# One program for cross-attention, its output projection and the network of a decoder layer

## The chip, the core and the metric

The kernel runs on one core of a Trainium2 chip. The core has TensorE (PE; weights are loaded by PEld), VectorE (DVE), ScalarE (ACT), GpSimd (POOL) and SyncE (SP), which here issues every DMA. The metric is the device time of one execution in microseconds; the time of a kernel is the median of its runs.

## What is computed

One layer of a decoder: four batches of 512 rows of 512 numbers, everything in float32.

```python
x = _layernorm(x + differential_attention(x))            # 16 heads, two score maps each
x = _layernorm(x + cross_attention(x, ctx_1024))
x = _layernorm(x + network(x))

# cross_attention, 16 heads of 32:
q = _ln((x @ Wq + bq).reshape(b, s1, H, HD), qn_w, qn_b)
k, v       # of the first 496 rows of the context, k normalised by head
k_dca, v_dca     # of its last 16 rows, with other weights
ctx = softmax(q k^T / sqrt(32)) v + softmax(q k_dca^T / sqrt(32)) v_dca
return ctx @ Wo + bo

# network, weights are integers minus 128, times a scale for each output:
return qlinear(silu(qlinear(x, gate)) * qlinear(x, up), down)   # 512 -> 1408 -> 512
```

Products in float32 accuracy are made of rounded parts: a number is the sum of a high part and a low part, and a product is the sum of three matmuls (high x high, high x low, low x high). A rounded integer weight of the network has no low part, so there two matmuls do; the kernel finds out at run time which case it has.

## The kernel before

It is four programs, each behind a barrier, called in `build` (L2165): `front` (L230: projections and self-attention, then the projections of cross-attention), `attention` (L1312), `cross_output` (L1810) and `ffn` (L1923). The first is not touched. Data goes from one to the next through HBM.

`attention` works on 16 groups, each of four heads of one batch, over all 512 queries and 512 keys (496 and 16). A group takes four steps, one for each 128 keys. Its work:

- SP gathers the stacked parts of queries and keys (L1495, six DMAs of 256 KB a group, into four slots) and writes four rows of negated maxima under the queries (`bias`, L1504).
- TensorE makes 16 plain scores a group (L1549, one matmul each, in two banks `ps_s`), only for the maxima. VectorE reduces each to its two maxima (L1695 over 496 keys, L1697 over 16). The 32 columns of maxima are turned (L1555), split into two parts (L1707, L1710) and become the rows that SP writes.
- TensorE makes the scores again, keys down and shifted by the maxima (L1571, two pairs a step); ScalarE takes the exponentials (L1656, 1024 columns).
- TensorE multiplies by the values, a set of four matmuls, one for each head, for every step, and one more for the last 16 keys; it sums by the same kind of set in three parts (L1604): the last step's keys with a mask, the three others, which GpSimd has added up (L1679, four adds a group), and the last 16 keys. ScalarE takes Ln and Exp of each sum (L1632, L1636), VectorE multiplies each result (L1727, L1730) and adds the two (L1740), and SP stores the group's result.

The order on TensorE is fixed by hand: `LEAD` (L1427) makes 26 entries of the score stream ahead of the first step, `SHARE` spreads 17 an iteration over the steps. The setup (constants, L1393 to L1400) is a block of its own, and the loop around runs once.

`cross_output` loads and splits its weights (`split_weights`, L116), then loads and splits all results, projects them, adds the residual and the bias, and normalises (L1900, L1806). `ffn` loads the integer weights and splits them (L157, L180) with a sum of squares of the low parts on TensorE (L192), finds the flag (L1952 to L1959), loads the normalised rows, turns them (L2134) and runs 44 chunks of 128 hidden columns: two times eight matmuls up, and eight down for the chunk ahead (L112 for all of them). VectorE makes hidden rows and their low part (L2086, L2091), ScalarE the activation and the high part (L2027, L2032), GpSimd the residual (L2044).

Of the kernel before, what the change touches and what calls it, by code (L numbers as in the profile page):

```python
# [35 lines left out]
P = 128  # L36
# [19 lines left out]
DMA = 16  # L56
LN_AND_EXP = "natural_log_exp_and_others"
SBUF_START = 16512

# [1252 lines left out]
def attention(nc, t, scratch, kind):  # L1312

    cross = kind == "cross"
    NHB = H // G if cross else 2 * H // G
    NH = UNROLLED * NHB
    RW = HW if cross else HD
    SCALE = float(RW) ** -0.5
    BIAS = 96
    ROWS = BIAS + (4 if cross else 2)  # L1330
    NK = MAIN if cross else S
    NM = 2 * 16 if cross else 16
    STEPS = NH * TT
    SLOTS, PB = 4, 4
    with ExitStack() as ctx:
        sb = lambda n, shape, dt=F32: ctx.enter_context(nc.sbuf_tensor(f"{kind}_{n}", shape, dt))
        q_stack = sb("q_stack", [P, SLOTS, 4, S], F32R)
        k_stack = sb("k_stack", [P, SLOTS, 4, S], F32R)
        probs = sb("probs", [P, PB, 4, S])
        partial = sb("partial", [P, 2, 4, S])  # L1340
        NV = TT + cross
        v = sb("v", [P, UNROLLED, NV, E])
        ones = sb("ones", [P, HW])
        ident = sb("ident", [P, P])
        head_mean = sb("head_mean", [P, P])
        key_rows = sb("key_rows", [P, S])
        neg_max = sb("neg_max", [P, 2, NM])
        m_hi, m_lo = sb("m_hi", [P, 2, P]), sb("m_lo", [P, 2, P])
        log_sum = sb("log_sum", [P, S])
        inv_sum = sb("inv_sum", [P, S])  # L1350
        first = sb("first", [P, S])
        out = sb("out", [P, 2, S])
        lam = sb("lam", [P, 4, HD])
        lam_sums = sb("lam_sums", [P, 2])
        lam_work = sb("lam_work", [P, 3, HD])
        neg_lam = sb("neg_lam", [P, 1])
        gamma = sb("gamma", [P, 2])
        diff = sb("diff", [P, 2, S])
        mean_sq = sb("mean_sq", [P, 2, S])
        ps_s = [ctx.enter_context(nc.psum_tensor(f"{kind}_ps_s{n}", [P, S], F32)) for n in range(2)]  # L1360
        ps_t = [ctx.enter_context(nc.psum_tensor(f"{kind}_ps_t{n}", [P, 2 * S], F32)) for n in range(2)]
        ps_o = ctx.enter_context(nc.psum_tensor(f"{kind}_ps_o", [P, S], F32))
        ps_l = ctx.enter_context(nc.psum_tensor(f"{kind}_ps_l", [P, S], F32))

        if cross:
            last_keys = sb("last_keys", [P, 2, HW])
            masks = sb("masks", [P, 2])


        sem = lambda n: ctx.enter_context(nc.semaphore(f"{kind}_{n}"))  # L1370
        const_in, const_set, lam_in, lam_done = sem("const_in"), sem("const_set"), sem("lam_in"), sem("lam_done")
        with nc.Block() as block:
            @block.sync
            def _(sp):
                sp.dma_start(ident[:, :], t["ident"]).then_inc(const_in, DMA)
                sp.dma_start(head_mean[:, :], t["head_mean"]).then_inc(const_in, DMA)
                if cross:
                    sp.dma_start(key_rows[BIAS:BIAS + 4, :], t["key_rows"]).then_inc(const_in, DMA)
                    sp.dma_start(masks[:, :], t["masks"]).then_inc(const_in, DMA)
                if not cross:  # L1380
                    for n, name in enumerate(("lambda_q1", "lambda_k1", "lambda_q2", "lambda_k2")):
                        sp.dma_start(lam[:, n, :], t[name].partition_broadcast(P)).then_inc(lam_in, DMA)
# [40 lines left out]

        LEAD = 6 * TT + (2 if cross else 4)  # L1427


# [487 lines left out]

def ffn(nc, t, scratch):  # L1923
# [314 lines left out]
```

## Time and profile before

| | us |
|---|---|
| median of 3 runs | 1636.02 (1633.31 to 1637.28) |
| the profiled execution, its own time | 1637.92 |
| its span | 1636.3 |
| TensorE busy (matmuls) | 1398.1, 85% |
| VectorE busy | 1039.6, 64% |
| ScalarE busy | 785.7, 48% |
| GpSimd busy | 629.3, 38% |
| mean granted TensorE clock | 0.922 |

The profile is one execution. Busy times say how long an engine had an instruction under way; a busy TensorE is not TensorE at its peak, as matmuls overlap. The granted clock is a share of 2.4 GHz; it has two levels, 1.0 and 0.5 (1.2 GHz), so 0.9 over a stretch is a fifth of it at the lower one. A row of the timeline is start, duration, engine, line, operation, output and input, and in brackets the idle time of the engine before it and what ended that.

### The profile page before, as it was taken

The numbers are of one execution on the slowest core, as the hardware profiler recorded it, in microseconds if no ns is written. First come the engines' busy times: TensorE is split into PE (matmuls) and PEld (weight loads), VectorE is DVE, ScalarE is ACT, GpSimd is POOL, SyncE is SP. The second block draws the span as 40 slices with busy tenths as digits, with TensorE's granted clock in tenths as the row PEclk, the third lists the DMA queues.
The fourth block names the chain that finished last, engine by engine and source line by source line (L and its number), as shares of the span: only waits on it lengthen the run. The fifth ranks groups of instructions, "written<-read, shape, count | busy, mean of one in ns | idle before, by whom it ended". The sixth has DMA issues, their size and how long they took to land. (4 is left out here: it accounts for less than half of the span.)

```text
span 1636.3 us, 20740 instructions
## 1 busy us (share of the span) xinstructions
PE 1398.1 (85%) x7023; PEld 801.8 (49%) x7023; DVE 1039.6 (64%) x1840; ACT 785.7 (48%) x1052; POOL 629.3 (38%) x310
## 2 busy tenths in 40 slices
PE   8989988888888888989973699999995847999996
PEld 6767333333333332667752233333331635888885
DVE  7756677777877775467552577777773864343443
ACT  4221566666666667467743054454445324232332
POOL 4223577777776567022111054444444600011011
PEclk9999799999999999999987598999998876999998
DMA  7563122222221221455332933333301654001101
GB/s 273 193 206 117 40 67 74 79 82 77 79 72 54 66 79 40 149 193 213 122 148 71 267 80 92 92 93 92 92 15 62 229 202 148 1 15 38 52 1 52
DMA packets 91313, 168.32 MB, mean 103 GB/s; under 512 B 15685, under 2 KB 18501, under 8 KB 90697
## 3 DMA queue, kind: packets, MB, share of 16 engines
q1 hardware_dynamic: 91208, 166.98, 32.0%
q8 instruction: 60, 0.98, 0.2%
q14 instruction: 45, 0.36, 0.1%
HBM read 104.00 MB, written 61.87 MB: 101 GB/s over the span
## 5 line engine op out<-in xcount | busy, mean ns | idle before, releaser
L1163 DVE TENSOR_REDUCE self_neg_max<-self_ps_s 128x1 f32<-128x512 f32 x512 | 322.9, 683 | 114.0 <-PE self_ps_s L703 114.0
L923 ACT ACTIVATE self_probs<-self_ps_t 128x1024 f32<-128x1024 f32 x256 | 248.6, 1022 | 108.3 <-PE self_ps_t L726 105.5
L1695 DVE TENSOR_REDUCE cross_neg_max<-cross_ps_s 128x1 f32<-128x496 f32 x256 | 171.2, 669 | 87.3 <-PE cross_ps_s L1549 85.3
L1066 POOL TENSOR_TENSOR self_partial<-self_probs 128x1024 f32<-128x1024 f32 x64 | 156.8, 2469 | 158.4 <-ACT self_probs L923 158.4
L703 PE MATMUL self_ps_s<-self_k_stack,self_q_stack 48*128 48x512 f32 x512 | 175.8, 444 | 38.7 <-DVE self_neg_max L1163 31.6
L1656 ACT ACTIVATE cross_probs<-cross_ps_t 128x1024 f32<-128x1024 f32 x128 | 125.4, 1022 | 147.6 <-PE cross_ps_t L1571 147.4
L1549 PE MATMUL cross_ps_s<-cross_k_stack,cross_q_stack 96*128 96x512 f32 x256 | 129.1, 514 | 55.9 <-DMA cross_k_stack<-scratch_ck 30.0
L751 PE MATMUL self_ps_o<-self_probs,self_v 128*32 128x512 f32 x1024 | 139.7, 618 | 24.3 <-DVE self_first L1193 12.6
L1066 POOL TENSOR_TENSOR self_partial<-self_partial,self_probs 128x1024 f32<-128x1024 f32 x64 | 157.3, 2481 | 2.7 <-ACT self_probs L923 1.5
L1679 POOL TENSOR_TENSOR cross_partial<-cross_probs 128x1024 f32<-128x1024 f32 x32 | 75.7, 2388 | 214.6 <-ACT cross_probs L1656 214.6
L1549 PEld LDWEIGHTS cross_ps_s<-cross_k_stack,cross_q_stack 96*128 96x128 f32 x256 | 54.0, 212 | 174.9 <-DVE cross_neg_max L1697 135.2
L2044 POOL TENSOR_TENSOR f_x<-f_scaled,f_x 128x512 f32<-128x512 f32 x16 | 20.1, 1287 | 307.9 <-DVE f_scaled L2057 307.8
L112 PE MATMUL ps_h<-f_y_hi,w_hi 128*128 128x512 f32 x352 | 138.0, 392 | 0.5 <-DVE f_y_lo L2065 0.5
L703 PEld LDWEIGHTS self_ps_s<-self_k_stack,self_q_stack 48*128 48x128 f32 x512 | 76.7, 191 | 125.3 <-DVE self_neg_max L1163 114.7
L112 PE MATMUL ps_h<-f_y_lo,w_hi 128*128 128x512 f32 x352 | 137.5, 391 | 0.0
L726 PE MATMUL self_ps_t<-self_q_stack,self_k_stack 50*128 50x512 f32 x512 | 128.8, 453 | 0.4 <-ACT self_probs L923 0.3
L1080 POOL TENSOR_TENSOR m_parts<-m_centred,m_parts 128x512 fp32r<-128x512 f32 x32 | 42.4, 1324 | 186.7 <-DVE m_parts L1185 186.7
L726 PEld LDWEIGHTS self_ps_t<-self_q_stack,self_k_stack 50*128 50x128 f32 x512 | 58.7, 191 | 89.4 <-issue 55.0
L2086 DVE SCALAR_TENSOR_TENSOR f_hidden<-ps_h,f_s_up,f_silu 128x512 f32<-128x512 f32 x44 | 33.0, 750 | 109.4 <-PE ps_h L112 109.3
L1571 PE MATMUL cross_ps_t<-cross_q_stack,cross_k_stack 100*128 100x512 f32 x256 | 89.1, 436 | 6.5 <-DMA cross_q_stack<-cross_m_lo 6.5
L1604 PE MATMUL cross_ps_o<-cross_probs,cross_v 128*32 128x512 f32 x640 | 84.7, 603 | 1.3 <-DVE cross_diff L1730 1.0
L1679 POOL TENSOR_TENSOR cross_partial<-cross_partial,cross_probs 128x1024 f32<-128x1024 f32 x32 | 76.3, 2407 | 0.0
(278 smaller groups left out, 2702.3 us busy)
## 6 DMA issues: line engine op xcount, KB each, us to landing
self_q_stack<-scratch_q SPq DMA_DIRECT2D x192, 64.0 KB, 2.2
self_k_stack<-scratch_k SPq DMA_DIRECT2D x192, 64.0 KB, 2.2
cross_q_stack<-scratch_cq SPq DMA_DIRECT2D x48, 256.0 KB, 4.0
cross_k_stack<-scratch_ck SPq DMA_DIRECT2D x48, 256.0 KB, 6.0
scratch_q<-parts SPq DMA_DIRECT2D x8, 1024.0 KB, 4.0
scratch_k<-parts SPq DMA_DIRECT2D x8, 1024.0 KB, 4.0
scratch_ck<-m_parts SPq DMA_DIRECT2D x16, 512.0 KB, 2.7
scratch_cq<-m_parts SPq DMA_DIRECT2D x16, 512.0 KB, 2.7
```

What stands on the lines that cost most here:

```text
L112: mm = pe.matmul(out, stationary[i], moving[j], start=first and n == 0, stop=last and n == len(terms) - 1)
L703: pe.matmul(bank[:, :], q_stack[rows, h % SLOTS, pair, n * P:(n + 1) * P], k_stack[rows, h % SLOTS, pair, :], start=True, stop=True).then_ ...
L726: mm = pe.matmul(slot[:, g, :], k_stack[rows, h % SLOTS, pair, c * P:(c + 1) * P], q_stack[rows, h % SLOTS, pair, :], start=True, stop=True)
L751: mm = pe.matmul(ps_o[HW * u:HW * (u + 1), :], v[:, batch, c, head * HW:(head + 1) * HW], probs[:, (TT * h + c) % PB, u, :], start=c == 0, ...
L923: act.activation(probs[:, st % PB, 2 * pair:2 * pair + 2, :], slot[:, :, :], ACT.Exp, scale=SCALE).then_inc(turn_read, 1)
L1066: pool.tensor_tensor(total, former if c == 1 else total, probs[:, st % PB, heads, :], ALU.add).then_inc(added, 1)
L1163: dve.tensor_reduce(neg_max[:, h % 2, col:col + 1], bank[:, :], AX_X, ALU.max, negate=True).then_inc(scores_read, 1)
L1549: pe.matmul(bank[:, :], q_stack[0:BIAS, h % SLOTS, u, n * P:(n + 1) * P], k_stack[0:BIAS, h % SLOTS, u, :], start=True, stop=True).then_in ...
L1571: mm = pe.matmul(ps_t[pair][:, i * S:(i + 1) * S], k_stack[0:ROWS, h % SLOTS, 2 * pair + i, c * P:(c + 1) * P], q_stack[0:ROWS, h % SLOTS, ...
L1656: act.activation(probs[:, st % PB, 2 * pair:2 * pair + 2, :].rearrange("p u n -> p (u n)"), ps_t[pair][:, :], ACT.Exp, scale=SCALE).then_i ...
L1679: pool.tensor_tensor(total, former if c == 1 else total, probs[:, st % PB, 2 * pair:2 * pair + 2, :], ALU.add).then_inc(sems["added"], 1)
L1695: dve.tensor_reduce(neg_max[:, h % 2, col:col + 1], bank[:, 0:NK], AX_X, ALU.max, negate=True)
```

## The change

`attention`, `cross_output` and `ffn` go; `back` takes their place. It is one block with hand-placed buffers (reusing memory of finished parts) and one hand-made order, `plan`, that every engine runs through.

- In a group, all three parts of the sums stand together ("sum") in the second step of the next group, in one of the two banks of shifted scores; Ln and Exp take both sums at once. The two quotients (N1, N2) and the values of the last 16 keys (d) stand in the third step. The sum of the two results ("D") is GpSimd's.
- One reduction of a score gives 32 maxima of 16 keys; after the 16th score of a group a copy and a second reduction give the 32 columns. Scores have three banks and are made in pairs, 14 entries (26 scores and one turn) ahead.
- Gathers start with the program; only the first batch of values is loaded ahead of the first maxima rows, and values have two slots.
- During groups 1 to 13 the network's weights are loaded, rid of 128, stored, rounded in place, and their largest number found (all numbers up to 256 have no low part). The low parts are made from a second load by GpSimd after the projection; TensorE waits for them only if they are needed.
- The projection's weights and inputs are split in the last groups; its 16 tiles stand in halves in the last steps and behind them, the first turn for the network before the 15th tile. Rows of two batches stay in memory, two go through HBM.

```python
CROSS_STEPS = (("S", "T0", "T1", "S", "p", "S"),
               ("T0", "sum", "S", "D", "S", "p", "T1"),
               ("N1", "T0", "S", "N2", "d", "T1", "S", "p", "S"),
               ("T0", "T1", "S", "p"))
...
    SLOTS, PB, NS = 4, 4, 3
    LEAD = 14
    plan = [("S", key) for token in stream[:LEAD] for key in token]
    for st in range(STEPS + 2 * TT):
        h, c = divmod(st, TT)
        plan.append(("step", st))
        for token in CROSS_STEPS[c]:
            if token == "S":
                if taken < len(stream):
                    plan += [("S", key) for key in stream[taken]]
                    taken += 1
                elif st > STEPS - TT and placed < len(halves):
                    plan.append(("wo", *halves[placed]))
...
            elif token == "p":
                if 2 <= st < STEPS + 2:
                    plan.append(("p", *divmod(st - 2, TT)))
            elif 1 <= h <= NH:
                plan.append((token, h - 1))
    for i, half in halves[placed:]:
        if (i, half) == (TURN_AT, 0):
            plan.append(("turn",))
        plan.append(("wo", i, half))
...
    # SyncE
    gather(0)
    gather(1)
    load_v(0)
    gather(2)
    bias(0)
    gather(3)
    load_v(1)
    bias(1)
    for h in range(NH):
        if h + SLOTS < NH:
            gather(h + SLOTS)
        if h + 2 < NH:
            bias(h + 2)
        if 0 <= h - 1 < len(UP):
            load_up(h - 1)
        if 0 <= h - 1 < FC:
            load_peek(h - 1)
        if 0 <= h - 2 < FC:
            store_peek(h - 2)
        if 0 <= h - 3 < len(UP):
            store_up(h - 3)
        if h in (NHB + 1, 2 * NHB + 1):
            load_v(h // NHB + 1)
        if h:
            store(h - 1)
...
    # TensorE
    def sums(h):
        i = slot_at["sum", h]
        pe.wait_ge(slot_read, i - 1)
        exp_done(pe, TT * h + TT - 1, 1)
        last = probs[:, (TT * h + TT - 1) % PB]
        by_head(ps_t[i % 2][:, 0, :], lambda u: last_keys[:, 0, :], last, True, False, products_done)
        by_head(ps_t[i % 2][:, 1, :], lambda u: last_keys[:, 1, :], last, True, True, products_done)
        pe.wait_ge(added, 4 * (h + 1))
        by_head(ps_t[i % 2][:, 0, :], lambda u: ones[:, :], partial[:, h % 2], False, True, slot_ready)
...
    pe.wait_ge(output_read, 2 * NH)
    pe.wait_ge(up_done, len(UP))
    pe.wait_ge(flag_done, 1)
    lo_parts = pe.value_load(largest[0:1, 2:3].bitcast(I32))
    with pe.If(lo_parts != 0):
        pe.wait_ge(lo_done, len(UP) + FC)
        network(THREE, THREE)
    with pe.Else():
        network(STATIONARY_WHOLE, MOVING_WHOLE)
...
    # ScalarE
    act.activation(log_sum[:, :, :], ps_t[i % 2][:, :, :], ACT.Ln).then_inc(slot_read, 1)
    act.activation(inv_sum[:, :, :], log_sum[:, :, :], ACT.Exp, scale=-1.0).then_inc(inverse_done, 1)
...
    if c == 0 and 0 <= h - 3 < FC:
        numbers_down(h - 3)
    if c == 1 and 0 <= h - 5 < len(UP):
        upper_up(h - 5)
    if c == 2 and 0 <= h - 3 < len(UP):
        numbers_up(h - 3)
...
    # GpSimd
    pool.wait_ge(output_read, 2 * h + 2)
    pool.tensor_tensor(out[:, h % 2, :], first[:, :], second[:, :], ALU.add).then_inc(out_done, 1)
...
    for n in range(len(UP)):
        pool.wait_ge(up_done, n + 1)
        pool.wait_ge(lo_in[n // EC], DMA)
        pool.tensor_tensor(up_lo[:, n, :], up_again[:, n, :], up_hi[:, n, :].bitcast(F32), ALU.subtract
                           ).then_inc(lo_done, 1)
...
    # VectorE
    dve.tensor_reduce(minima[:, h % 2, col, :], tile[:, :].rearrange("p (g k) -> p g k", k=DCA), AX_X,
                      ALU.max, negate=True).then_inc(scores_read, 1)
    if col == 15:
        dve.tensor_copy(neg_max[:, h % 2, 16:32], minima[:, h % 2, :, SEGMENTS - 1])
        dve.tensor_reduce(neg_max[:, h % 2, 0:16], minima[:, h % 2, :, 0:SEGMENTS - 1], AX_X, ALU.min
                          ).then_inc(maxima_done, 1)
...
    if c == 3 and 0 <= h - 5 < len(UP):
        peak_up(h - 5)
    if c == 1 and 0 <= h - 3 < FC:
        peak_down(h - 3)
```

## Rows read from the trace of the kernel before

**Rows 1.** The busy time by stretch (busy us and instructions of each engine, clock, DMA).

```profile
888.20:932.58 44.38, 18.23 (x27) 7.20 (x27) 23.17 (x56) 1.28 (x1) 0.00 (x0) 0.50 0.84 241
932.58:1225.80 293.22, 270.31 (x1359) 108.11 (x1360) 218.33 (x526) 145.59 (x169) 131.63 (x56) 0.91 0.33 81
...
1258.30:1338.00 79.70, 48.80 (x192) 38.41 (x192) 57.17 (x86) 21.06 (x33) 25.40 (x16) 0.80 0.50 177
1338.00:1375.40 37.40, 20.74 (x149) 16.02 (x150) 22.04 (x23) 19.20 (x22) 0.00 (x0) 0.50 0.79 295
1375.40:1636.30 260.90, 246.98 (x1106) 203.91 (x1104) 102.89 (x167) 77.42 (x118) 20.14 (x16) 0.98 0.07 25
```

**Rows 2.** The timeline of the start of attention, all engines.

```profile
896.37 1.29 SPq L1495 DMA_DIRECT2D cross_q_stack<-scratch_cq  x3
...
904.89 1.22 PE L1549 MATMUL cross_ps_s<-cross_k_stack,cross_q_stack 96*128 96x512 f32 x2 [30.05 <-DMA cross_k_stack<-scratch_ck]
...
919.82 0.28 DVE L1710 TENSOR_TENSOR cross_m_lo<-cross_ps_s,cross_m_hi 32x128 fp32r<-32x128 f32 x1
...
922.00 0.59 SPq L1504 DMA_DIRECT2D cross_q_stack<-cross_m_lo  x1
...
932.58 1.22 PE L1571 MATMUL cross_ps_t<-cross_q_stack,cross_k_stack 100*128 100x512 f32 x2 [6.55 <-DMA cross_q_stack<-cross_m_lo]
```

**Rows 3.** The timeline of TensorE in one group.

```profile
1009.73 0.50 PE L1549 MATMUL cross_ps_s<-cross_k_stack,cross_q_stack 96*128 96x512 f32 x1 [1.55 <-DVE cross_neg_max L1697]
...
1016.16 0.49 PE L1549 MATMUL cross_ps_s<-cross_k_stack,cross_q_stack 96*128 96x512 f32 x1
1016.59 1.07 PE L1604 MATMUL cross_ps_o<-cross_probs,cross_v 128*32 128x512 f32 x8
1017.58 0.50 PE L1549 MATMUL cross_ps_s<-cross_k_stack,cross_q_stack 96*128 96x512 f32 x1
1017.91 0.64 PE L1571 MATMUL cross_ps_t<-cross_q_stack,cross_k_stack 100*128 100x512 f32 x2
...
1018.62 0.63 PE L1571 MATMUL cross_ps_t<-cross_q_stack,cross_k_stack 100*128 100x512 f32 x2
```

**Rows 4.** The timeline of TensorE behind the score stream.

```profile
1229.86 1.92 PE L1604 MATMUL cross_ps_o<-cross_probs,cross_v 128*32 128x512 f32 x16 [0.46 <-DVE cross_diff L1730]
```

**Rows 5.** The view of one line, for two lines of VectorE (min/median/max).

```profile
L1740 DVE TENSOR_TENSOR cross_out<-cross_diff,cross_first x16: 691/2518/2541, 963.7 to 1255.0; 128x512 f32<-128x512 f32 x16
...
L1141 DVE TENSOR_REDUCE self_lam_work<-w_raw x8: 679/686/686, 41.6 to 81.2; 128x16 f32<-128x512 f32 x8
```

**Rows 6.** The busy time by stretch, for three short stretches.

```profile
41.00:82.00 41.00, 38.42 (x163) 31.31 (x162) 29.19 (x47) 9.84 (x15) 11.99 (x8) 0.96 0.51 193
...
1009.70:1014.00 4.30, 4.11 (x16) 1.56 (x16) 3.42 (x10) 1.94 (x2) 0.00 (x0) 0.78 1.04 223
1015.90:1027.00 11.10, 11.10 (x66) 4.59 (x63) 7.96 (x21) 6.40 (x9) 7.31 (x4) 1.00 0.08 28
```

**Rows 7.** The groups of instructions by line (busy us, mean ns of one).

```profile
L1656 ACT ACTIVATE cross_probs<-cross_ps_t 128x1024 f32<-128x1024 f32 x128 | 125.4, 1022 | 147.6 <-PE cross_ps_t L1571 147.4
...
L1679 POOL TENSOR_TENSOR cross_partial<-cross_probs 128x1024 f32<-128x1024 f32 x32 | 75.7, 2388 | 214.6 <-ACT cross_probs L1656 214.6
...
L2044 POOL TENSOR_TENSOR f_x<-f_scaled,f_x 128x512 f32<-128x512 f32 x16 | 20.1, 1287 | 307.9 <-DVE f_scaled L2057 307.8
```

**Rows 8.** The groups by line and shape, from 1338 to 1368 us.

```profile
L180 ACT ACTIVATE w_hi<-w_raw 128x1408 fp32r<-128x1408 int32 x8 | 11.0, 1377 | 12.7 <-DMA w_raw<-in_wg 11.4 <-DMA w_raw<-in_wu 1.3
```

**Rows 9.** The timeline of the start of the network.

```profile
1371.70 4.09 PE L2134 MATMUL ps_h<-f_ident,f_x 128*128 128x128 f32 x16 [6.19 <-issue]
...
1381.77 0.69 DVE L2091 TENSOR_TENSOR f_h_lo<-f_hidden,f_h_hi 128x512 fp32r<-128x512 f32 x1 [0.77 <-ACT f_h_hi L2032]
...
1383.68 0.39 PE L112 MATMUL ps_y<-w_hi,f_h_hi 128*128 128x512 f32 x1
```

**Rows 10.** The DMA issues from 888 to 960 us (KB each, median us to landing).

```profile
cross_q_stack<-cross_m_lo SPq DMA_DIRECT2D x5, 8.0 KB, 1.9
```

More of the change, by code:

```diff
@@ L58 @@
 SBUF_START = 16512
+WHOLE = 256.0
 def loop_over_batch(nc, ctx, names, build, batches):
@@ new lines, in load_down @@
+                def load_down(part):
+                    if part == 0:
+                        sp.wait_ge(x2_done, 2 * TT)
+                        product(sp, "d", NH - NHB - 1)
+                    else:
+                        product(sp, "d", NH - 1)
+                    a, b = ((0, 5), (5, FC))[part]
+                    for n in range(2):
+                        sp.wait_ge(peek_out[n], DMA * ((FC + 1 - n) // 2))
+                    sp.dma_start(down_raw[:, a:b, :], scratch["down"][a:b].rearrange("c p e -> p c e")
+                                 ).then_inc(down_in[part], DMA)
@@ new lines, in _ @@
+                    if h == NH - SLOTS + 2:
+                        load_o(1)
+                load_o(2)
+                load_z(2)
+                for k in range(EC - 1):
+                    load_o_last(k)
+                store(NH - 1)
+                load_z(3)
+                load_o_last(EC - 1)
+                load_down(1)
+                load_down(0)
+                stored(NH - 2)
+                sp.dma_start(s_down[:, :], t["sd"].partition_broadcast(P)).then_inc(scales_in, DMA)
+                sp.dma_start(s_up[:, :, :], t["s_up"]).then_inc(scales_in, DMA)
@@ new lines, in shifted, with by_head, values @@
+                    mm.then_inc(slot_ready, 1)
+                def by_head(out, weights, moving, start, stop, done):
+                    for u in range(4):
+                        mm = pe.matmul(out[HW * u:HW * (u + 1), :], weights(u), moving[:, u, :], start=start, stop=stop)
+                    mm.then_inc(done, 1)
+                def values(h, c):
+                    exp_done(pe, TT * h + c, 1)
+                    batch, hb = divmod(h, NHB)
+                    if c == 0:
+                        if hb == 0:
+                            pe.wait_ge(v_in[batch % 2], DMA * (batch // 2 + 1))
+                        if h:
+                            pe.wait_ge(output_read, 2 * h)
+                    by_head(ps_o, lambda u: v[:, batch % 2, c, (4 * hb + u) * HW:(4 * hb + u + 1) * HW],
+                            probs[:, (TT * h + c) % PB], c == 0, c == TT - 1, products_done)
@@ L2152, in network @@
                     down(len(chunks) - 1, down_terms)
-                lo_parts = pe.value_load(largest[0:1, 1:2].bitcast(I32))
+                for key in plan:
+                    if key[0] == "S":
+                        scores(key[1])
+                    elif key[0] == "T":
+                        shifted(*key[1:])
+                    elif key[0] == "p":
+                        values(*key[1:])
+                    elif key[0] == "sum":
+                        sums(key[1])
+                    elif key[0] == "d":
+                        others(key[1])
+                    elif key[0] == "wo":
+                        projection(*key[1:])
+                    elif key[0] == "turn":
+                        pe.wait_ge(slot_read, NSLOTS)
+                        turn(0)
+                pe.wait_ge(output_read, 2 * NH)
+                pe.wait_ge(up_done, len(UP))
+                pe.wait_ge(flag_done, 1)
+                lo_parts = pe.value_load(largest[0:1, 2:3].bitcast(I32))
                 with pe.If(lo_parts != 0):
+                    pe.wait_ge(lo_done, len(UP) + FC)
                     network(THREE, THREE)
```

1353 lines of the change are left out of this document (684 added, 669 removed).

## The prediction, made before the change was run

> **What bounds the kernel now.** First the table of stretches [rows 1]: six stretches after the unchanged first program, with busy time, clock and DMA share. Attention from its first shifted scores (932.58) to the end of its score stream (1225.80) is TensorE's: busy 270.31 of 293.22 us at a mean clock of 0.91. The stretches before 932.58, from 1258.30 to 1338 (output projection) and from 1338 to 1375.40 (splitting the network's weights) leave TensorE at 18.23 of 44.38, 48.80 of 79.70 and 20.74 of 37.40: setup, loads and barriers. The last stretch, 260.90 us, is the network with TensorE all but full.
>
> Then the timeline at the start [rows 2]: gathers are issued from 896.37, scores start at 904.89, the second part of the first maxima is done at 919.82, yet the first shifted scores start at 932.58, released by the DMA that carries that row. SP had issued three gathers (1.57 MB each) and all four batches of values (1.31 MB each) ahead of it, 9.96 MB on one queue. The stretch moved 241 GB/s x 44.38 us = 10.7 MB, all after 896.37, that is 295 GB/s; 9.96 MB at that rate take 33.8 us, 930.2. So the start waits for bytes.
>
> Then TensorE within a group (one group is four heads) [rows 3]. Start to start at full clock: pair of shifted scores and one score 0.71 us for three matmuls, 0.237 each; a score ahead of a set of four products 0.43, so 0.19 for entering; the set 0.99; the score behind it 0.33, 0.09 too much. Two sets in a row are busy 1.92 where one is 1.07 [rows 3, 4], so a further set costs 0.86. An isolated set costs 0.99 + 0.19 + 0.09 = 1.27. A group before has eight isolated sets and 32 score matmuls: 8 x 1.27 + 32 x 0.237 = 17.7 us. The group in fact takes 20.3: the stream behind the lead has 246 entries at 17 a group, 14.47 groups in 293.22 us. The difference is 2.6: at clock 0.91 18% of the time is at the lower level (1.2 GHz) and half of that, 1.8 us, is lost; the rest is the wait of 1.55 us that opens the group [rows 3]. This wait ends with VectorE's score reduction, which queued behind the sum of the two results. That sum took 2.52 us where its shortest took 0.69 [rows 5]. After the wait the granted clock is 0.78 for 4.3 us, then 1.00 for eleven [rows 6].
>
> **The change part by part, against the profiled execution** (span 1636.30, its own time 1637.92, 1.9 above the median 1636.02).
>
> Start. The setup block and its barrier go; gathers start at about 888.8 instead of 896.37, so scores at 888.8 + 8.5 = 897.3 [rows 2]. Values of one batch instead of four stand ahead of the first maxima row: 6.03 MB, 20.4 us at 295 GB/s, through by 909.4, so the bytes no longer decide. Now the chain does: 18 scores at 0.69 [rows 5], the two gathering steps of the maxima (estimate 0.85, the segmented reduction of 0.686 [rows 5] and a small copy), the turning and splitting (0.6) and 0.4 of first latency: 911.5; four issues in 2.5 us [rows 2] and 1.9 to land [rows 10]: 916. The reduction in 32 segments I take at 0.686, the row of one in 16 segments [rows 5]; at 0.8 the start would come 2 us later. First shifted scores at 916: 16.6 us gained. If the queue is still full then, it is up to 925.
>
> A group. The two reductions per score become one of 0.686; one gathering reduction and copy are added; the sum of results moves to GpSimd (1.29 [rows 7]); Ln and Exp of the two sums become one of 1024 columns each, about the 1.02 of an exponential [rows 7]. VectorE: 16 x 0.686 + 0.85 + 0.6 + two quotients at 0.69 (the shortest instruction of this size with two tensors [rows 5]) = 13.8. ScalarE: 8 x 1.02 [rows 7] + 2.04 = 10.2. GpSimd: 4 x 2.39 + 1.29 = 10.9. TensorE: the three sums now stand together, so five isolated sets and one block of three: 6 x 1.27 + 2 x 0.86 = 9.34, plus 32 x 0.237 = 7.58 and a transpose of 0.1: 17.0. TensorE is the longest, and the 2.52 us that made it wait is no longer in VectorE's queue, so I take the full clock. 17.0 is the floor.
>
> What a group must carry besides, in groups 3 to 13, is the network's weights: on ScalarE two passes of 1.38 [rows 8] and one of 512 columns, 0.5 by its size, 13.5 in all, still under 17; on VectorE maxima of 1408 (0.686 x 1408 / 512 = 1.9) and of 512 columns, 16.4 in all in groups 5 to 12. This is near TensorE's 17.0, and the long one stands ahead of a pair of scores: 0.7 us each in 8 groups, 5.6; none if the third score buffer covers it, 1.9 each (15) if it doesn't at all. On SP's queue: 1.44 MB of up weights, 0.52 of down weights, beside 1.83 of gather and results. Gathers move 223 GB/s at a DMA share of 1.04 [rows 6], weights 295 at 0.79 [rows 1]: 8.2 + 1.96 / 373 GB/s = 5.3, 13.5 us of a group of 17. They fit, and the maxima row, asked for some 9 us ahead of its use, stands behind a gather and what is left of the weights. I take nothing for this, 2 us for two groups that load values, and 3 us a group as the bad end.
>
> GpSimd beside VectorE: the 0.69 us sum that took 2.52 ran under an add of 2.39 [rows 5, 7], so an instruction with two SBUF operands waits for GpSimd. No row shows an SBUF reduction beside an add: its price is from 0 to one add, 2.39, 35 times (one a group, 8 and 11 over the weights), up to 84 us of VectorE's time, of which what lies over TensorE's 17 us would show. I take 0, because the eight segmented reductions from SBUF took 679 to 686 ns [rows 5] in a stretch in which GpSimd works 11.99 of 41 us [rows 6].
> The Trainium skill (SBUF — State Buffer, Who interferes with whom) says that a VectorE instruction with two SBUF inputs is blocked by GpSimd's reads and a reduction on trn2 never is; the rows of the sum agree with the first half, and by the second the price is 0 too. It speaks against the change in the network, where the low parts move to GpSimd beside VectorE's two-operand subtraction.
>
> TensorE's work after 916, all at full clock: 256 shifted matmuls 60.7; 230 scores after a lead of 26 (as before: 14 entries) 54.5; 16 x 9.34 of sets 149.4; transposes 1.5; projection 192 x 0.237 45.5; the first turn 3 (estimate: the 4.09 us of [rows 9] ran partly at the lower clock). Sum 314.6. Stalls: 5.6 for the maxima, 2 for values, 3 for the handover (the last group's chain of sums, inverse, quotients, store, load and split is about 24 us beside 30 us of projection for the first twelve tiles), 2 for a clock that starts low: 13. End of the projection: 916 + 327.6 = 1243.6. Before it was 1338, and the weights until 1375.4: those 37.4 us now lie beside attention, and cost what is listed above.
>
> Network. Reading the flag and branching was hidden under a load before: TensorE stood 6.19 us between [rows 9], the upper bound; I take 5 with the clock's fall, 0 at best. From its first product 260.9 as before [rows 1]. Added: low parts on GpSimd, eight of 1408 columns (1.29 x 1408 / 512 = 3.5 us). VectorE's low part of the hidden rows ends at 1382.46, the products that need it start at 1383.68 [rows 9]: 1.2 us of cover. Behind an operation of 3.5 it waits 1.75 on average, 0.74 over the cover in the mean of all positions, in 5 chunks: 4, and 1 for the last batch's norm: 5. If VectorE never waits 0, at worst 11. Total 1243.6 + 5 + 260.9 + 5 = 1514.5, with the 1.6 around the span 1516.1, against the median 1.9 less: **1514 us**, 122 less.
>
> **The rivals.**
> - The clock still falls in every group (another gap, as TensorE waiting for GpSimd's adds inside the sums). For: it fell in each group at one gap of 1.55. Against: that gap's cause leaves the queue. The old 2.6 us x 16 = 42: 1556.
> - The DMA queue holds the maxima rows. For: this is how the start lost its time, and the share comes to 0.8. 3 us x 11 groups: 1547.
> - GpSimd's loop becomes the bound. The result sum stands in its queue ahead of three adds, which the next sums need, which the next result needs: 1.29 + 7.17 + 0.99 + 2.04 + 0.69 + 0.99 + 0.69 = 13.9 without waits, with two pairs of scores ahead on VectorE (2.7) and a copy blocked once (2.4) 19.0. Over 17.5, the group that the sum above comes to with its stalls, that is 1.5 x 16: 1538.
> - The work doesn't overlap at the end as meant: the 24 us chain lies bare: 1538.
> - Slower than before: TensorE's clock stays at the lower level. 314.6 us of work double; the 122 us are lost once 39% of it runs at half; all of it gives 1829. For: 0.78 after a gap. Against: 1.00 for eleven us in the same group.
> - Better: no stalls (13), branch and low parts free (10): 1491; with isolated sets 0.1 cheaper in all 96 places, 1481.
>
> **How the numbers follow.** Forecast (1496 to 1531) 0.50; clock 0.14; DMA queue 0.12; GpSimd's loop 0.12; no overlap 0.06; better 0.04; slower 0.02. The range has to reach over 1556 with the forecast's own error and to 1482 at the low end: 1482 to 1563, which leaves out the slow case, half of the better one and sums of two rivals. A measurement of this kernel can tell about 0.3%, 5 us, from no change; only the last rival and a broken overlap with others come there: faster 0.97, same 0.01, slower 0.02.
>
> **What would show it.** First shifted scores at about 916 after the start at 888; group spacing near 17.5 us with a granted clock at 1.00; VectorE idle in every group, its quotients not behind a two-operand sum; the projection's last product at about 1244 and the network's first within 5 us; the low parts of the hidden rows longer than 0.69 only in the first ten chunks. Wrong if: a group takes over 19 us (then look whether the sums wait for GpSimd's adds, or the shifted scores for a maxima row), the clock in attention is under 0.95, or the projection's tiles 12 to 15 wait for the last group's result.

## The result, and the profile after

| | before | after |
|---|---|---|
| median of the runs, us | 1634.69 (4 runs, 1633.31 to 1637.28) | 1507.85 (4 runs, 1503.03 to 1513.61) |
| ratio, 95% interval | | 0.9224 (0.9185 to 0.9262) |
| profiled execution: own time, span, us | 1637.92, 1636.30 | 1503.03, 1501.2 |
| mean granted clock of TensorE | 0.922 | 0.957 |

The predicted 1514 is 6 us above the median. The busy time by stretch of the kernel after (us; busy us and instructions of TensorE, its weight loads, VectorE, ScalarE, GpSimd; granted clock; DMA share; GB/s) answers to [rows 1]:

```profile
882.20:909.32 27.12, 17.22 (x29) 8.11 (x29) 21.97 (x39) 1.28 (x1) 0.00 (x0) 0.50 0.94 239
909.32:997.31 87.99, 87.82 (x481) 40.12 (x481) 69.04 (x119) 55.71 (x57) 52.76 (x25) 0.93 0.66 174
997.31:1134.58 137.27, 133.64 (x777) 56.92 (x778) 118.07 (x192) 99.40 (x102) 86.55 (x41) 1.00 0.80 223
1134.58:1158.70 24.12, 20.82 (x99) 8.56 (x99) 18.69 (x27) 12.01 (x14) 12.03 (x6) 0.79 0.32 111
1158.70:1173.95 15.25, 13.39 (x83) 4.07 (x82) 11.29 (x10) 11.67 (x15) 10.60 (x6) 1.00 0.50 174
1173.95:1197.61 23.66, 23.66 (x129) 13.03 (x130) 16.22 (x19) 9.06 (x12) 19.92 (x12) 1.00 0.29 96
1197.61:1242.00 44.39, 38.30 (x170) 28.36 (x170) 35.08 (x57) 15.43 (x31) 15.37 (x11) 0.96 0.39 128
1242.00:1501.20 259.20, 246.24 (x1104) 203.19 (x1104) 114.92 (x174) 79.73 (x120) 62.57 (x35) 0.99 0.18 67
```

882.20 is the second program's first instruction, 909.32 its first shifted scores, the next bounds are starts of logarithms of a group's sums, and the network's products start at 1242.18. Of the 135.1 us between the two spans, 6.0 lie ahead of 882.20, in code that the change leaves alone. The start went from 44.38 us to 27.12 (17.3), first shifted scores to the network's first product from 442.8 (932.58 to 1375.40) to 332.9 (110), the network from 260.9 to 259.0 (1.9). The logarithms stand 16.45 to 16.48 us apart in the first four intervals (65.86 us of TensorE in 65.86, clock 1.00), 17.13 to 17.19 in the next eight, which carry a maximum over 1408 columns, then once 24.12.

TensorE inside one of the first groups, by its timeline, answers to [rows 3, 4]:

```profile
948.56 1.07 PE L1748 MATMUL cross_ps_o<-cross_probs,cross_v 128*32 128x512 f32 x8
949.55 1.19 PE L1742 MATMUL cross_ps_t<-cross_q_stack,cross_k_stack 100*128 100x512 f32 x4
950.58 0.62 PE L1720 MATMUL cross_ps_s<-cross_k_stack,cross_q_stack 96*128 96x512 f32 x2
951.13 1.07 PE L1748 MATMUL cross_ps_o<-cross_probs,cross_v 128*32 128x512 f32 x8
...
961.53 1.92 PE L1748 MATMUL cross_ps_t<-cross_probs,cross_last_keys 128*32 128x512 f32 x16
963.27 1.04 PE L1748 MATMUL cross_ps_t<-cross_partial,cross_ones 128*32 128x512 f32 x8
964.24 0.73 PE L1720 MATMUL cross_ps_s<-cross_k_stack,cross_q_stack 96*128 96x512 f32 x2
```

A set takes 0.99 and no wait stands in the group. Two score matmuls ahead of a set take 0.55, 0.08 over 2 x 0.237; four behind a set 1.03, again 0.08 over. An isolated set so costs 1.15, where the prediction had 1.27.

The group of 24.12 us, in the timeline of all engines, opens and closes with ScalarE's logarithm:

```profile
1134.58 1.02 ACT L1907 ACTIVATE cross_log_sum<-cross_ps_t 128x1024 f32<-128x1024 f32 x1 [1.72 <-PE cross_ps_t L1748]
...
1142.79 3.94 DVE L2135 TENSOR_TENSOR o_w_lo<-o_w_raw,o_w_hi 128x512 fp32r<-128x512 f32 x2
...
1143.37 5.57 POOL L2035 TENSOR_TENSOR cross_partial<-cross_partial,cross_probs 128x1024 f32<-128x1024 f32 x2
...
1147.38 0.79 PE L1720 MATMUL cross_ps_s<-cross_k_stack,cross_q_stack 96*128 96x512 f32 x1 [2.86 <-DVE cross_minima L2104]
...
1147.85 2.24 DVE L2135 TENSOR_TENSOR o_w_lo<-o_w_raw,o_w_hi 128x512 fp32r<-128x512 f32 x2
...
1158.70 1.02 ACT L1907 ACTIVATE cross_log_sum<-cross_ps_t 128x1024 f32<-128x1024 f32 x1 [2.24 <-PE cross_ps_t L1748]
```

The low parts of the projection's weights, alone 0.68 each, lie under GpSimd's adds, stand in VectorE's queue ahead of score reductions, and TensorE waits 2.86 us for the next reduction; the granted clock of the group is 0.79. The projection shows the same pair of engines:

```profile
1204.96 1.30 POOL L2042 TENSOR_TENSOR cross_out<-cross_first,cross_second 128x512 f32<-128x512 f32 x1 [5.11 <-DVE cross_second L2130]
...
1206.21 5.54 POOL L2049 TENSOR_TENSOR o_z<-o_z,o_bo 128x512 f32<-128x512 f32 x4
...
1206.34 5.70 DVE L2171 TENSOR_SCALAR f_x<-f_x,o_moments,o_rstd 128x512 f32<-128x512 f32 x4
...
1212.78 0.47 PE L113 MATMUL cross_ps_s<-o_w_hi,o_hi 128*128 128x512 f32 x1 [3.02 <-DVE o_lo L2140]
...
1216.31 0.47 PE L113 MATMUL cross_ps_s<-o_w_hi,o_hi 128*128 128x512 f32 x1 [1.90 <-DVE o_lo L2140]
...
1218.00 0.76 PE L113 MATMUL cross_ps_s<-o_w_hi,o_hi 128*128 128x512 f32 x1 [0.75 <-DVE o_lo L2140]
```

GpSimd idles 5.11 us for the last sum of results, then adds the bias of the third batch just as VectorE norms the second: four instructions take 5.70 us where a later batch's four take 1.90. What they hold up reaches TensorE as waits of 3.02, 1.90 and 0.75. Last, branch and network:

```profile
1242.18 0.47 PE L113 MATMUL cross_ps_t<-f_y_hi,f_up_hi 128*128 128x512 f32 x1 [0.26 <-issue]
...
1273.04 3.59 DVE L2272 TENSOR_TENSOR f_h_lo<-f_hidden,f_h_hi 128x512 fp32r<-128x512 f32 x1 [0.77 <-ACT f_h_hi L2016]
...
1276.78 0.47 PE L113 MATMUL cross_ps_s<-f_down_hi,f_h_hi 128*128 128x512 f32 x1
```

At the branch TensorE stands 0.26 us, where it stood 6.19 [rows 9]. The longest low part of the hidden rows, 3.59, ends at 1276.63, 0.15 ahead of the products that wait for it.

### The profile page after: what moved, and what is told of

Read it like the earlier page. It is cut to its first block and busy times, and to the rows that moved or that the text cites. A ratio compares the mean times of both kernels' runs of the same rounds, so it can differ in the third digit from the quotient of the medians.

```text
span 1501.2 us, 20030 instructions
## 1 busy us (share of the span) xinstructions
PE 1346.6 (90%) x6891; PEld 781.5 (52%) x6891; DVE 1011.1 (67%) x1603; ACT 786.3 (52%) x1036; POOL 691.3 (46%) x345
## 5 line engine op out<-in xcount | busy, mean ns | idle before, releaser
L2104 DVE TENSOR_REDUCE cross_minima<-cross_ps_s 128x32 f32<-128x512 f32 x256 | 162.5, 683 | 43.1 <-PE cross_ps_s L1720 40.4
L113 PE MATMUL cross_ps_t<-f_y_hi,f_up_hi 128*128 128x512 f32 x352 | 137.4, 390 | 0.8 <-DVE f_y_lo L2178 0.5
L113 PE MATMUL cross_ps_t<-f_y_lo,f_up_hi 128*128 128x512 f32 x352 | 137.0, 389 | 0.0
L1720 PE MATMUL cross_ps_s<-cross_k_stack,cross_q_stack 96*128 96x512 f32 x256 | 100.8, 480 | 29.5 <-DMA cross_k_stack<-scratch_ck 22.4
L1720 PEld LDWEIGHTS cross_ps_s<-cross_k_stack,cross_q_stack 96*128 96x128 f32 x256 | 49.2, 207 | 95.8 <-DVE cross_minima L2104 48.2
L2268 DVE SCALAR_TENSOR_TENSOR f_hidden<-cross_ps_t,f_s_up,f_silu 128x512 f32<-128x512 f32 x44 | 33.0, 750 | 96.5 <-PE cross_ps_t L113 94.8
L1742 PE MATMUL cross_ps_t<-cross_q_stack,cross_k_stack 100*128 100x512 f32 x256 | 80.2, 426 | 0.2 <-ACT cross_probs L1899 0.2
```

The lines of the kernel that those rows point to most:

```text
L113: mm = pe.matmul(out, stationary[i], moving[j], start=first and n == 0, stop=last and n == len(terms) - 1)
L1720: pe.matmul(tile[:, :], q_stack[0:STACK, h % SLOTS, u, n * P:(n + 1) * P], k_stack[0:STACK, h % SLOTS, u, :], start=True, stop=True).then_ ...
L2104: dve.tensor_reduce(minima[:, h % 2, col, :], tile[:, :].rearrange("p (g k) -> p g k", k=DCA), AX_X, ALU.max, negate=True).then_inc(scores ...
```

## The experiments

All edits are to the kernel after. The first program's length varies between executions (first score from 885.81 to 900.37 us), so effects of 3 to 10 us are read from the profile, as span less start of the first score; the medians stand beside them. The last two columns are one profiled execution a row. Up to the first logarithm, where the kernel after and runs 5 to 10 and 12 do the same work, the time from the first score still varies by 0.9 us (40.1 to 41.0), so less than 1 us in the last column counts as no effect.

| run | median us | ratio to before (95%) | span - first score | against after |
|---|---|---|---|---|
| after | 1507.85 | 0.9224 (0.9185 to 0.9262) | 1501.2 - 891.18 = 610.0 | |
| 1 sum on VectorE | 1504.53 | 0.9203 (0.9182 to 0.9225) | 1507.2 - 898.09 = 609.1 | -0.9 |
| 2 and two score buffers | 1532.29 | 0.9375 (0.9354 to 0.9396) | 1531.0 - 894.81 = 636.2 | +26.2 |
| 3 sums a step earlier | 1537.32 | 0.9422 (0.9395 to 0.9449) | 1529.9 - 885.81 = 644.1 | +34.1 |
| 4 more bytes ahead | 1517.26 | 0.9283 (0.9259 to 0.9307) | 1515.7 - 895.16 = 620.5 | +10.5 |
| 5 bias adds earlier | 1501.06 | 0.9170 (0.9146 to 0.9194) | 1501.1 - 897.97 = 603.1 | -6.9 |
| 6 weight splits later | 1507.45 | 0.9200 (0.9184 to 0.9217) | 1509.7 - 900.37 = 609.3 | -0.7 |
| 7 maxima in halves | 1501.25 | 0.9173 (0.9149 to 0.9196) | 1500.4 - 893.74 = 606.7 | -3.3 |
| 8 edits 5, 6 and 7 | 1492.98 | 0.9120 (0.9105 to 0.9134) | 1489.9 - 889.03 = 600.9 | -9.1 |
| 9 weights' low parts on GpSimd | 1503.24 | 0.9175 (0.9138 to 0.9213) | 1503.4 - 894.24 = 609.2 | -0.8 |
| 10 edits 5, 7 and 9 | 1497.01 | 0.9140 (0.9109 to 0.9172) | 1495.2 - 895.34 = 599.9 | -10.1 |
| 11 lead of 10 pairs | 1649.56 | 1.0053 (1.0002 to 1.0104) | 1648.5 - 892.69 = 755.8 | +145.8 |
| 12 edits of 10, a reduction for the copy | 1488.14 | 0.9079 (0.9040 to 0.9118) | 1485.8 - 893.22 = 592.6 | -17.4 |

**1 and 2, what took the wait out of a group.** The sum of a group's results goes back to VectorE, behind the second quotient; in run 2 the scores also use two of the three buffers.

```diff
-                    elif key[0] == "D":
-                        combine(key[1])
...
+                        if key[0] == "N2":
+                            combine(key[1])
...
-                    if i >= NS:
-                        pe.wait_ge(scores_read, i - NS + 1)
-                    tile = ps_s[i % NS]
+                    if i >= 2:
+                        pe.wait_ge(scores_read, i - 1)
+                    tile = ps_s[i % 2]
```

> The sum of a group's two results goes back from GpSimd to VectorE, behind the second quotient; three score buffers stay. Theory A (the sum in VectorE's queue was what made TensorE wait 1.55 us a group and the clock fall): groups go from 16.47 us to 19 to 20.3, the time to 1548 to 1569 us. Theory B (VectorE has 3.5 us of slack in a group and the third score buffer covers an instruction of 2.5): groups stay under 17.2, the time is 1508 to 1519 us.

> As the run before, and the scores use two of the three buffers, as they did before the change. Theory A (the sum alone makes the wait): the time of the run before, within 5 us. Theory B (the third buffer is what covers it): TensorE waits 1 to 1.6 us a group again and the clock falls with it, groups of 18 to 20.3, 1532 to 1569 us.

Run 1: groups of 16.93 to 16.97 and 17.80 to 17.85 us, 0.5 to 0.7 more than after. From the first logarithm to the last that is 271.6 instead of 266.2. From there to the network's first product it is 37.8 instead of 44.6, since GpSimd's bias adds no longer wait behind the last sum (the norm of the second batch takes 1.90 there). The two cancel: moving the sum to GpSimd is worth nothing in this change. Run 2: groups of 18.53 to 18.55, then 19.21. Its waits of TensorE from 960 to 1015 us (total, times, longest; after has one of 0.5 there):

```profile
PE cross_ps_s L1720 <- DVE cross_minima L2096: 2.0, 3, 0.7
PE cross_ps_s L1730 <- DVE cross_minima L2096: 1.7, 3, 0.6
```

The third score buffer is worth 18.55 - 16.97 = 1.6 us a group with the sum on VectorE, and the place of the sum 0.5 with three buffers. That is theory B. In both runs the sum takes about 1.3 us in a group (1.28 to 1.32), not the 2.52 of before [rows 5], and TensorE's wait of 0.7 in run 2 ends with the first score reduction behind it. So what 2.52 would cost with two buffers is not shown. And the clock that theory A of run 1 and theory B of run 2 connected with the wait did not fall: in run 2 it is 1.00 from 959.80 to 1015.40 and from 1034.60 to 1169.

**3, the sums' place.**

```diff
-CROSS_STEPS = (("S", "T0", "T1", "S", "p", "S"),
-               ("T0", "sum", "S", "D", "S", "p", "T1"),
+CROSS_STEPS = (("S", "T0", "T1", "sum", "S", "p", "S"),
+               ("T0", "S", "D", "S", "p", "T1"),
```

> The three sums of a group stand in its follower's first step, behind the two pairs of shifted scores, instead of the second step: about 2.9 us earlier. In the trace after, the last add of GpSimd ends at 1130.92 and the set that needs it starts at 1133.47, so it would then be asked for at about 1130.6. Theory A (the sums only wait for the adds): 0.3 to 1 us a group, 1513 to 1524 us. Theory B (every such gap lets the clock fall as the gap of 1.55 did before): 2 to 2.6 us a group, 1540 to 1550. Theory C (the place doesn't matter): 1508 within 5.

Groups of 18.5 to 21.1 us. Two waits in one of them, in TensorE's timeline:

```profile
966.01 0.27 PE L1730 MATMUL cross_ps_s<-cross_ident,cross_neg_max 128*32 128x128 f32 x1 [0.97 <-DVE cross_neg_max L2112]
...
978.35 1.07 PE L1748 MATMUL cross_ps_t<-cross_probs,cross_last_keys 128*32 128x512 f32 x8 [1.74 <-ACT cross_probs L1899]
```

The size is near that of theory B, the cause mostly that of neither: the sums wait for the last exponentials (four waits, 4.3 us from 925 to 1000 us), not for GpSimd's adds, and the transpose of the maxima waits for VectorE. The clock stayed at 1.00 over these four groups and six of the next eight. In the other two, the longest, it fell:

```profile
1038.90:1059.95 21.05, 18.66 (x98) 7.35 (x99) 14.57 (x24) 12.77 (x14) 10.66 (x5) 0.92 0.91 255
1079.51:1100.63 21.12, 18.77 (x98) 7.46 (x99) 14.58 (x24) 12.78 (x13) 10.65 (x5) 0.92 0.74 200
```

In the first, TensorE waits 0.98, 0.45 and 0.96, and the clock is 0.65 from 1056 to 1060 us, behind the last two. So theory B's fall of the clock happens, but in two groups of twelve. The place in the second step is worth 2 us or more a group, because by then the exponentials are done.

**4, bytes ahead of the first maxima row.**

```diff
                 gather(2)
-                bias(0)
                 gather(3)
                 load_v(1)
+                bias(0)
```

> The fourth gather and the second batch of values are issued ahead of the first maxima row: 8.9 MB ahead of it instead of 6.0. Theory A (the row waits for the bytes ahead of it in the queue): at 295 GB/s they are through 30.2 us after the first issue, so the first shifted scores come 32 to 35 us after the start of the second program instead of 27.1, and the time is 5 to 8 us longer: 1513 to 1516. Theory B (the chain of scores, reductions and the row's own transfer sets the start): 27 to 28 us, 1508.

```profile
910.03 0.59 SPq L1541 DMA_DIRECT2D cross_q_stack<-cross_m_lo  x1
...
923.92 2.08 PE L1742 MATMUL cross_ps_t<-cross_q_stack,cross_k_stack 100*128 100x512 f32 x4 [10.47 <-DMA cross_q_stack<-cross_m_lo]
```

Issued in time, the row lets TensorE go 13.9 us later. The first gather is issued at 886.33 in this run, so 8.9 MB take 37.6 us: 237 GB/s, where the same quotient before is 9.96 MB in 36.2 us, 275. The mechanism is theory A's, its size larger. With 6.0 MB ahead, as in the kernel after, the chain decides and the start takes 27.1 us. The margin is narrow: at 237 GB/s the 6.03 MB, issued from 882.56, are through at about 908.0 (an estimate), 1.3 us ahead of the first shifted scores, and the row's DMAs land after 3.3 us instead of 1.9 [rows 10].

**5, the bias adds of the third batch.**

```diff
                     elif key[0] == "D":
+                        if key[1] == NH - 1:
+                            for n in range(TT):
+                                residual_bias(2, n)
                         combine(key[1])
...
-                for batch in range(2, B):
-                    for n in range(TT):
-                        residual_bias(batch, n)
+                for n in range(TT):
+                    residual_bias(3, n)
```

> On GpSimd the bias adds of the third batch stand ahead of the last sum of results instead of behind it, where GpSimd idled 5.11 us. Theory A (in the projection TensorE's waits of 3.02, 1.90 and 0.75 us come from VectorE's norm and low parts, slowed by GpSimd's bias adds beside them): the norm of the second batch goes from 5.70 to about 1.9 us, the stretch from the last logarithm to the network's first product from 44.6 to 37 to 39, the time to 1499 to 1503. Theory B (the tail waits for the last results themselves, whatever GpSimd does): 43 to 45 us and 1508.

```profile
1202.13 9.99 POOL L2049 TENSOR_TENSOR o_z<-o_z,o_bo 128x512 f32<-128x512 f32 x8
...
1213.64 1.90 DVE L2173 TENSOR_SCALAR f_x<-f_x,o_moments,o_rstd 128x512 f32<-128x512 f32 x4
...
1219.01 0.47 PE L113 MATMUL cross_ps_s<-o_w_hi,o_hi 128*128 128x512 f32 x1 [0.58 <-DVE o_lo L2142]
```

As theory A said: the norm takes 1.90, the waits shrink to 0.58 and 0.34, and the stretch from the last logarithm (1204.91) to the network (1241.99) is 37.1 us.

**6 and 9, the long group.** Run 6 puts the splits of the projection's weights one step later; run 9 leaves them in place and moves their low parts to GpSimd. The first diff is run 6's, the second run 9's, on VectorE and then on GpSimd.

```diff
+    WO_AT = {4: (0, 1), 5: (2, 3)}
...
-                        for k in SPLIT_AT.get(key[1] - TT * (NH - 3), ()):
+                        for k in WO_AT.get(key[1] - TT * (NH - 3), ()):
```

```diff
-                        for k in SPLIT_AT.get(key[1] - TT * (NH - 3), ()):
-                            lower_wo(k)
...
+                        if key[1] == TT * (NH - 2):
+                            for k in range(EC):
+                                lower_wo(k)
```

> The four splits of the projection's weights stand one step later in ScalarE's and VectorE's queues (steps 56 and 57 instead of 55 and 56), where GpSimd is between its adds. Theory A (the group of 24.1 us comes from four low parts at 1.5 to 2 us each under GpSimd's adds, ahead of score reductions): each falls to 0.7 and the group to 17 to 19 us, the time to 1501 to 1503. Theory B (the group is long by something else: the load of the weights, the last gathers, GpSimd): 22 to 24 us, 1507.

> The four low parts of the projection's weights are made by GpSimd, in its idle stretch of some 7.6 us behind the adds of one group, instead of by VectorE. Theory A (their 1.5 to 2.3 us each in VectorE's queue, under GpSimd's adds, make the long group): that group goes from 24.1 (23.1 one step later) to 17 to 18 us, the time to 1500 to 1502. Theory B (the long group comes from something else that both runs share): 22 to 24 us, 1507.

Run 6: the group takes 23.11 us. VectorE runs ahead of the steps, and the later place is again under an add:

```profile
1153.24 4.71 POOL L2036 TENSOR_TENSOR cross_partial<-cross_partial,cross_probs 128x1024 f32<-128x1024 f32 x2
...
1154.57 4.53 DVE L2136 TENSOR_TENSOR o_w_lo<-o_w_raw,o_w_hi 128x512 fp32r<-128x512 f32 x2 [0.51 <-ACT o_w_hi L1933]
...
1159.75 0.80 PE L1721 MATMUL cross_ps_s<-cross_k_stack,cross_q_stack 96*128 96x512 f32 x1 [3.96 <-DVE cross_minima L2105]
```

So it missed the gap it was aimed at and tells nothing against theory A. Run 9: that group falls to 16.50, but the next goes from 15.25 to 21.24, and the sum of both from 39.4 to 37.7:

```profile
1151.64 4.98 POOL L2046 TENSOR_TENSOR o_w_lo<-o_w_raw,o_w_hi 128x512 fp32r<-128x512 f32 x4
1152.53 6.42 DVE L2119 COPY cross_neg_max<-cross_minima 128x16 f32<-128x16 f32 x1
...
1156.56 2.35 POOL L2035 TENSOR_TENSOR cross_partial<-cross_probs 128x1024 f32<-128x1024 f32 x1
...
1159.67 0.37 PE L1730 MATMUL cross_ps_s<-cross_ident,cross_neg_max 128*32 128x128 f32 x1 [5.08 <-DVE cross_neg_max L2120]
```

A copy of 16 columns, 0.17 us in every other group, waits until GpSimd's five instructions are through, and TensorE waits 5.08 for what follows it. Theory A's cause for the first group holds; the same contention came back at another instruction.

**7, 8 and 10, the long maxima, and edits together.** In run 7 each maximum over 1408 columns becomes two over 704, in two steps.

```diff
-                        if c == 3 and 0 <= h - 5 < len(UP):
-                            peak_up(h - 5)
+                        if c >= 2 and 0 <= h - 5 < len(UP):
+                            peak_up(h - 5, c - 2)
```

> Each maximum over 1408 columns of the up weights is made in two of 704 in two steps. Theory A (one instruction of 1.9 us outlasts what the third score buffer covers, one of 0.95 doesn't): the eight groups of 17.15 us go to 16.5, the time to 1502. Theory B (it is VectorE's whole work in a group that counts): 17.0 to 17.2, 1507.

> The three edits together (bias adds earlier, splits of the projection's weights later, maxima in halves). If each works as its theory A says and they don't meet: 1508 - 6.5 - 6 - 5.3 = 1490 us; if the theories B hold, 1506 to 1509.

> Maxima in halves, the third batch's bias adds ahead of the last sum, and the low parts of the projection's weights on GpSimd. The first two took 3.4 and 6.9 us off the time from the first score to the end; with 6 for the third the sum is 16: 1491. By theory B of the third, 1497.

Run 7's eight groups are mostly 16.82 to 16.86 instead of 17.15, between the two theories: 0.3 of the 0.7 us is the length of the one instruction, the rest stays. Run 8 gives 9.1 us, where its parts give 6.9 + 0.7 + 3.3 = 10.9; run 10 gives 10.1, the 6.9 + 3.3 of its first two. The weights on GpSimd add nothing, theory B's outcome, by the copy that run 9 shows.

**11, the lead.** `LEAD = 10` for `LEAD = 14`.

> Scores run 10 pairs ahead instead of 14. In the trace after, the maxima row of a group is split at 933.64 and its first shifted scores start at 941.44: 7.8 us, of which four issues (2.5) and 1.9 to land are needed, so 3.4 are spare. Four of nine entries a group later is 7.3 us later. Theory A (the depth is what hides the row's way): TensorE waits 3.9 us a group, 15 times: 1560 to 1575. Theory B (the depth is more than is needed): within 10 us of 1508.

TensorE's waits from 930 to 1140 us, and the busy time around one of them:

```profile
PE cross_ps_t L1742 <- DMA cross_q_stack<-cross_m_lo: 31.9, 8, 4.9
PE cross_ps_s L1730 <- DVE cross_neg_max L2112: 10.8, 7, 1.6
```

```profile
1000.00:1007.00 7.00, 1.94 (x12) 0.55 (x11) 4.34 (x8) 1.53 (x2) 5.40 (x3) 1.00 0.03 7
1007.00:1016.00 9.00, 8.05 (x26) 3.34 (x30) 3.17 (x5) 3.31 (x4) 0.00 (x0) 0.51 0.94 261
1016.00:1027.00 11.00, 10.68 (x65) 3.96 (x58) 6.80 (x11) 6.37 (x7) 4.18 (x3) 0.94 0.32 68
```

The wait for the row is 31.9 / 8 = 4.0 us, against the 3.9 worked out, but the time rises by 146, not 59. A second wait of 1.5 us for the maxima comes with it. Behind the two, TensorE runs at its lower level (0.51) for 9 us, and groups take 24 to 31 us. It is the slower rival of the prediction, in part: with the lead four pairs shorter the whole gain is gone.

**12, the copy as a reduction.** The copy takes the last of 32 segments' minima; a reduction over that one element gives the same.

```diff
-                            dve.tensor_copy(neg_max[:, h % 2, 16:32], minima[:, h % 2, :, SEGMENTS - 1])
+                            dve.tensor_reduce(neg_max[:, h % 2, 16:32],
+                                              minima[:, h % 2, :, SEGMENTS - 1:SEGMENTS], AX_X, ALU.min)
```

> As the run of the three edits before it (maxima in halves, bias adds earlier, projection weights' low parts on GpSimd), and the copy of 16 columns that took 6.42 us under GpSimd's four low parts, where it takes 0.17 elsewhere, is made by a reduction over one element. Theory A, by what the Trainium skill (SBUF — State Buffer, Who interferes with whom) says of reductions on trn2, of which this kernel's own show no slow one: it takes about 0.2 us there, TensorE's wait of 5.08 goes, the two groups of 16.5 and 22.0 become 16.5 and 16.5 to 17.5, and the time falls 5 us under that run. Theory B (whatever VectorE reads from SBUF waits for GpSimd's run, or the low parts come too late for the projection): the second group stays at 21 to 22 us and the time the same.

```profile
1147.83 5.00 POOL L2045 TENSOR_TENSOR o_w_lo<-o_w_raw,o_w_hi 128x512 fp32r<-128x512 f32 x4
...
1148.71 0.18 DVE L2120 TENSOR_REDUCE cross_neg_max<-cross_minima 128x16 f32<-128x16 f32 x1
```

Beside the same run of GpSimd it takes 0.18. The two groups are 16.48 and 15.24, 7.3 us less than run 10 from the first score to the end, and the median is 1488.14: the fastest version, whose interval lies below that of the change itself. The Trainium skill (SBUF — State Buffer, Who interferes with whom) counts copy and tensor_scalar among the instructions that can contend with GpSimd's SBUF accesses, and says that a reduction on trn2 never does. The copy (6.42 against 0.17), the norm (1.43 against 0.48 each) and this reduction agree.

## Why the prediction came out as it did

The time lies in the range and 6 us from the forecast, but 6.0 us of the gain between the two profiled executions lie in code that the change doesn't touch, so the forecast is less close than it looks. By stretch, in the profiled executions:

| step of the prediction | forecast, us | measured, us | difference |
|---|---|---|---|
| second program's first instruction at | 888.2 | 882.2 | -6.0 |
| from there to the first shifted scores | 27.8 | 27.1 | -0.7 |
| sets of products, 16 groups | 16 x 9.34 | 16 x (16.46 - 7.58 - 0.1) = 16 x 8.78 | -9.0 |
| stalls for the maxima over 1408 | 5.6 | 8 x (17.15 - 16.46) = 5.5 | -0.1 |
| stalls for the loads of values | 2 | none seen | -2 |
| slow clock at the start | 2 | 9.7 x 0.5 (clock 0.50) + 12.4 x 0.08 (clock 0.92) = 5.8 | +3.8 |
| projection's weights on VectorE | 0 | 24.12 - 16.46 = 7.7 (no maximum over 1408 in this group) | +7.7 |
| handover to the projection | 3 | waits 3.02 + 1.90 + 0.75 + 0.35, and 1.6 at the lower clock | +4.6 |
| branch | 5 | 0.3 | -4.7 |
| network | 265.9 | 259.0 | -6.9 |

The differences add up to -13.3, and the span is 1514.5 - 1501.2 = 13.3 under the forecast. So 332.6 us from the first shifted scores to the network, against 332.9 measured, is a sum of errors that cancel, which is luck.

- **Right in mechanism and size:** the start (the bytes no longer decide, the chain does; run 4 shows the other case); a group set by TensorE, at full clock, GpSimd's loop no bound (it waits 3.2 to 4.7 us for VectorE ahead of the sums of results); the price of the long maxima; the DMA queue, which fits at a share of 0.80.
- **Mis-sized, "1.27" for an isolated set:** 1.15. The entering cost of 0.19 was read from a score between two sets, which also holds the cost of leaving the first. The lines of the kernel before, below, show both cases: 0.33 for a score behind shifted ones, so 0.09 to enter a set, and 0.43 for one between sets. With 0.99 + 0.09 + 0.09 = 1.17 the group of before needs 8 x 1.17 + 7.58 = 16.9, and the 3.4 up to 20.3 are the 1.8 of slow clock and the wait of 1.55. In the prediction's own sum these two, 3.35 together, did not fit into the 2.6 that it had left for them.

```profile
1019.09 0.40 PE L1549 MATMUL cross_ps_s<-cross_k_stack,cross_q_stack 96*128 96x512 f32 x1
1019.42 1.07 PE L1604 MATMUL cross_ps_l<-cross_probs,cross_last_keys 128*32 128x512 f32 x8
1020.42 0.50 PE L1549 MATMUL cross_ps_s<-cross_k_stack,cross_q_stack 96*128 96x512 f32 x1
1020.85 1.06 PE L1604 MATMUL cross_ps_o<-cross_probs,cross_v 128*32 128x512 f32 x8
```

- **Failed, the whole credit for the moved sum ("the 2.52 us that made it wait is no longer in VectorE's queue"):** run 1 puts the sum back and costs 0.5 us a group; run 2 shows the third score buffer at 1.6. The prediction named the buffer only as cover for the maxima. What the move gained in the groups was paid back at the projection. How much of the wait of before the sum made alone stays open, as it took only 1.3 us in these runs.
- **Failed, the price of GpSimd beside VectorE at 0:** true for the 35 reductions that read SBUF, for which it was meant (1607 to 1609 ns for the eight over 1408 columns, each of them beside GpSimd's adds, 658 to 677 for the others). But VectorE's queue also holds the weights' low parts and the projection's low parts and norm, and these do wait: 7.7 us in one group and most of the 7.6 at the handover. The prediction weighed the price for the reductions alone. These others, the low parts with two operands like the sum of [rows 5], and the norm, got no term, and the handover's 3 us held none of it.
- **Failed, the clock's reason:** "the 2.52 us that made it wait is no longer in VectorE's queue, so I take the full clock". The clock was full, but a wait alone does not decide it. Run 2 kept 1.00 with waits of up to 0.7 us, and run 3 in ten groups of twelve with waits of up to 1.74. Run 3 lost it in two groups whose longest waits are 0.98 and 0.97, and run 11 at 4.0 and 1.5. Before, a wait of 1.55 was enough [rows 3, 6]. What it takes is not settled.
- **Failed, the branch and the network:** the branch was priced by a gap that stood behind a load; behind the projection's products it is 0.26. The cover of the hidden rows' low part was read at the first chunk, 1.2 us; in a steady chunk it is 1276.78 - 1273.73 = 3.05 (start 1273.04, 0.69 alone), and the longest delay was 3.59 - 0.69 = 2.9. The network also began at full clock.

Not tried: two score buffers with the sum on GpSimd, two reductions per score as before, the three sums apart, and the two programs kept separate. Their shares in the gain of a group and of the overlap stay argued from the traces.

## What to carry to other kernels

Before work is moved off the queue that the bounding engine waits on, price one more buffer there, and look at what the moved work stands ahead of on its new engine, at the end of the loop too. When VectorE and GpSimd both read SBUF, list every VectorE instruction that can lie beside a GpSimd run, tiny copies included, and give the ones on the bounding engine's path a form that doesn't wait. Effects smaller than the spread of an untouched stretch are read from a mark behind that stretch.

## What was not expected of the hardware

The copy of 16 columns was held 6.42 us, longer than any single GpSimd instruction there: it waited for five in a row. The norm's instructions beside the bias adds were slower by 1 us each but took turns with them (four in 5.70 beside four in 5.54). And TensorE's clock held through single waits of 1.74 us in one order of work, and fell in two groups of the same run behind waits of 0.45 to 0.98 us. In the kernel before it fell behind one of 1.55 (0.53 and 0.61 in the 4 us from 1012 to 1016).
